# One quantization step instead of three behind each matmul group of the next slab's first feed-forward

## What was changed

`cpump` is called after each of the 32 groups of `a_finish`. It puts one step of `c_steps` there instead of up to three. The loop behind `a_finish` is as it was, and takes the steps that are left.

```diff
             cg = c_steps()
 
             def cpump():
-                for _ in range(3):
-                    if next(cg, "DONE") == "DONE":
-                        break
+                next(cg, "DONE")
             if g + 1 < NSL:
                 a_finish(g + 1, pump_fn=cpump)
             while next(cg, "DONE") != "DONE":
```

## What the kernel has to compute

```python
def ffn(x, weight):                       # called on a layer-normed x
    alpha = max(mean(|weight|), EPS)
    w_q = clip(round(weight / alpha), -1, 1)
    beta = max(max(|x|, axis=-1) / 127, EPS)
    x_q = clip(round(x / beta), -127, 127)
    return (x_q @ w_q.T) * alpha * beta

x = x + 0.5 * ffn(layernorm(x), W)        # first feed-forward
x = x + attn(layernorm(x), Wq, Wk, Wv, Wg, Wo, gamma, beta)   # gated linear attention, output projection
x = x + 0.5 * ffn(layernorm(x), W)        # second feed-forward, same weight
```

## Baseline

| | value |
|---|---|
| time, median of 2 runs | 8987.05 us (8940.33 to 9033.76) |
| the profiled execution's own time | 8939.39 us |
| its span, slowest core | 8937.8 us |
| spans of the eight cores | 8899.7 to 8937.8 us |
| busy: matmul (PE) | 4506.8 us, 50% of the span |
| busy: weight loads (PEld) | 2948.7 us, 33% |
| busy: VectorE (DVE) | 4349.8 us, 49% |
| busy: ScalarE (ACT) | 2449.6 us, 27% |
| mean granted TensorE clock, slowest core | 0.746 |
| chain that ended last | DVE 38%, PE 37%, DMA 10%, ACT 8%, issue 6% |

### Its profile

The page is one execution under the profiler, slowest core; times in us unless marked ns, Lnnn a source line. Parts: engine busy times, 40 slices in busy tenths (PEclk is TensorE's granted clock), DMA queues, the critical chain, the costliest instruction groups (busy, mean ns, idle before and its releaser), DMA issues.

```text
span 8937.8 us, 90738 instructions; the slowest of 8 cores (8899.7 to 8937.8 us)
## 1 busy us (share of the span) xinstructions
PE 4506.8 (50%) x30082; PEld 2948.7 (33%) x30210; DVE 4349.8 (49%) x5155; ACT 2449.6 (27%) x3840; POOL 218.7 (2%) x408
## 2 busy tenths in 40 slices
PE   0003743477245752467344772467524773447753
PEld 0002421363134521354133531344213631335342
DVE  5512256613855248432656138452575237562356
ACT  0211232213222232323323232223322233232312
POOL 1010000000000000000000000000000000000000
PEclk9999965689567875679656895678756895668866
DMA  6397410143012410243011520124102430114211
GB/s 198 113 299 199 116 36 10 52 132 99 0 38 77 122 57 0 57 109 108 20 37 39 132 85 0 48 83 113 50 0 62 114 108 11 38 48 127 71 38 57
DMA packets 956780, 693.85 MB, mean 78 GB/s; under 512 B 118656, under 2 KB 929664, under 8 KB 941984
## 3 DMA queue, kind: packets, MB, share of 16 engines
q1 hardware_dynamic: 923136, 520.15, 21.0%
q0 software_dynamic: 33184, 167.88, 6.2%
HBM read 620.84 MB, written 83.89 MB: 79 GB/s over the span
## 4 chain that ended last, share of the span: by engine, by line
DVE 38%; PE 37%; DMA 10%; ACT 8%; issue 6%; DVEq 1%; ACTq 0%; SPq 0%; POOL 0%; POOLq 0%
PE pj L217 34%; DVE uw L208 14%; DVE S L208 8%; DVE st L208 4%; ACT xqT L212 3%; DMA fat<-s_f 2%; ACT y L212 2%; DVE bq L208 2%; DVE mtile L208 2%; DVE mnx L208 2%; DVE qs L208 2%; PE pT L337 1%; DVE y L208 1%; DMA fat<-s_o 1%; DVE Asb L208 1%
## 5 line engine op out<-in xcount | busy, mean ns | idle before, releaser
L217 PE MATMUL pj<-fat,xqT 128*128 128x256 bf16 x12288 | 1574.3, 296 | 716.4 <-DVE x1b L208 310.0
L217 PE MATMUL pj<-xl2T,hw 128*128 128x512 bf16 x6016 | 1479.5, 411 | 354.9 <-ACT sg L212 282.7
L217 PEld LDWEIGHTS pj<-fat,xqT 128*128 128x128 bf16 x12288 | 1284.1, 105 | 1006.3 <-issue 771.7
L208 DVE SCALAR_TENSOR_TENSOR uw<-bq,uw 128x1024 f16<-128x1024 f16 (+1 forms) x704 | 1067.3, 1516 | 81.4 <-DVE uw L208 2.8
L217 PEld LDWEIGHTS pj<-xl2T,hw 128*128 128x128 bf16 x6144 | 632.7, 104 | 1164.2 <-issue 562.7
L208 DVE TENSOR_SCALAR gb<-gb 128x512 f32<-128x512 f32 x128 | 54.6, 427 | 1344.2 <-ACT gb L212 1344.2
L212 ACT ACTIVATE bq<-uw,bias 128x1024 f16<-128x1024 f16 x512 | 587.6, 1148 | 263.4 <-DVE uw L208 262.8
L217 PE MATMUL pj<-v,fat 32*128 32x128 bf16 x2048 | 302.7, 299 | 556.2 <-DVE S L208 556.2
L337 PE MATMUL pT<-identt,hw 128*128 128x128 bf16 x512 | 70.6, 290 | 933.8 <-DVE S L208 698.4
L217 PE MATMUL pj<-S,xqT 128*32 128x128 bf16 x512 | 107.3, 287 | 851.3 <-DVE S L208 604.0
L217 PE MATMUL pj<-fat,xl2T 128*128 128x256 bf16 x4096 | 468.7, 279 | 56.8 <-DMA fat<-s_v 54.8
(11 more groups left out here) (134 smaller groups left out, 4967.3 us busy)
## 6 DMA issues: line engine op xcount, KB each, us to landing
hw<-s_qkg SPq DMA_DIRECT2D x256, 768.0 KB, 6.6
fat<-s_f SPq DMA_DIRECT2D x256, 512.0 KB, 5.4
fat<-s_v SPq DMA_DIRECT2D x128, 512.0 KB, 5.4
fat<-s_o SPq DMA_DIRECT2D x128, 512.0 KB, 5.3
out<-ost POOLq DMA_DIRECT2D x256, 128.0 KB, 3.6
s_qkg<-y SPq DMA_DIRECT2D x48, 512.0 KB, 9.4
ost<-fw POOLq DMA_DIRECT2D x16, 1024.0 KB, 5.7
qs<-fw POOLq DMA_DIRECT2D x16, 1024.0 KB, 5.9
```

What stands on the lines that cost most here:

```text
L208: return p.emit("vector", lambda e, a=args, k=kw: getattr(e, meth)(*a, **k), inc="VD")
L217: e.matmul(o, l, r, start=s0, stop=s1, tile_position=t, skip_group_check=sk),
```

## Expected

VectorE was taken to bound the shared stage; 112 us to the last eviction plus a 37 us tail gave 149 instead of 172.5, 165 us saved over seven slabs off 8939: 8780 us, between 8720 and 8880 8 times in 10.

## On the chip

The edit saved 2.6% of the run time.

The ratio of the changed kernel's time to that of the kernel before is 0.974, with a 95% interval of 0.9666 to 0.9814: it is faster, and whether by more than 2% the interval leaves open. The lowest times are 8725.83 and 8936.23 us, and the two profiled executions took 8727.68 and 8939.39 us.

A forecast was written before the change was run, and what follows sets the result against it.

The forecast's parts named there:

- overlap: In the shared stage, matmul groups that ran alone hide under quantization steps; 149 us instead of 172.5, 165 us in all.
- the shared stage: Next slab's feed-forward matmuls beside present slab's quantization: 112 us first to last eviction where 154.8 stood; VectorE work about 108.
- The tail: After the last group: nine left-over steps, about 28 us, then tile 3's transposes and weight load; 37 us instead of 17.8.
- Slower by turns: Shared stage: group and step in turn, 220 us plus tail, +85 us a slab, 9530 us; over 2% slower 0.03.
- the reckoning by hidden groups: Two steps behind a group: 12 groups alone, then transposes and load; 167 us a stage instead of 173.4, 8895 us.

## Looking back

### Why the prediction was right, and which term was mis-sized

**The main cause is overlap, and it was forecast.** The prediction said that VectorE bounds the shared stage, that 40 quantization steps are 117 us of its work wherever they stand, and that one step behind every group instead of three behind the first 14 hides the matmul groups that ran alone after them. The traces show it: the stretch in which those groups ran alone, 29.42 us in the second slab and 29 to 31 in each of the seven, is gone, and VectorE's busy time is the same (4349.9 and 4349.8 us). A stage, from the first eviction of these groups to the second feed-forward's first matmul, took 173.4 us before and 144.0 after. With all 40 steps put among the groups and none left for the end, it takes 153.4 us. These 20.0 us are the part of the hidden groups. The sum for the second slab comes close: 29.4 us less 18 more evictions among the steps at 0.59 us with their gap, 10.6 us, make 18.8, and the steps themselves took about 1 us less (134.9 - 32 x 0.59 = 116.0 against 125.4 - 14 x 0.59 = 117.1), together about 20.

**The tail was sized rightly, but it is no cost.** The prediction put the left-over steps on the debit side, with the transposes of tiles 0 to 2 under them: 37 us after the last eviction where 17.8 us had stood. 38.1 us were measured. But the steps have to be done somewhere, and at the end they cover work of other engines. When none is left for the end, a stage is 9.4 us longer than in the changed kernel (8791.13 us in all); when the transposes of all tiles wait for the last tile, it is 8.4 us longer (8801.27 us). This is the rest of the gain: 20.0 + 9.4 = 29.4 us a slab.

**The term that was mis-sized is the shared stage.** The prediction reckoned 108 us of VectorE work, and then took 112 us, for groups that take 3.57 us at TensorE's lower clock. 106.05 us were measured, which is VectorE's own pace: TensorE was not at the lower clock. The mean granted clock was 0.96 in that stretch, most of it at the level of 2.4 GHz, and most groups took 1.91 us and were done before VectorE got to their evictions; before it was 0.62, partly at 1.2 GHz, with waits of about 5 to 7 us ahead of the groups. Now most waits are 1.35 to 2.42 us. The Trainium skill, "TensorE: Matmul & The Clock Gate", section "HAM oscillation — how this bites in real kernels", describes matmul bursts that start at the lower clock again because of the waits between them, which are waits for DMA there; the two traces agree for waits for evictions, 0.62 with the long waits and 0.96 with the short ones. So VectorE stayed the bound, and its own sum, 108 us, was nearer than the 112 that the prediction took. With 144.2 instead of 149 us, the second slab gained 28.4 us and not 23.5; over seven slabs 205.7 us were saved in this stage and not 165. The range of 8720 to 8880 us held the four lowest times (8725.83 to 8738.18 us), but only just, near its lower end. The forecast time, 8780 us, was 1.8% below the kernel before, and most of the chance, 0.61, stood on a change within 2%; the ratio is 0.974, and its interval, up to 0.9814, does not settle on which side of 2% the change lies.

**The clock is a companion, not the cause.** TensorE's busy time fell by 128.4 us, which could be read as the gain. With 12 matmul groups of no use added to the shared stage of the kernel before, its granted clock rose from 0.62 to 0.76, and the stretch that VectorE paces stayed at 125.48 us (125.38 before). TensorE is waiting there, so faster matmuls only wait longer. The stretch that the change removed had been granted 0.99 already. With none of the steps left for the end, the granted clock was 0.82 in the same stretch, and VectorE's 40 steps and 32 evictions took 134.9 us, against 134.3 in the changed kernel at 0.96. How far the clock helps one step behind every group stays open: at 3.57 us a group would have been about as long as a step with its eviction (3.4 us), by an estimate from the rows, and the changed order with the clock held low was not tried.

**Slower by turns did not happen.** The prediction's way to a slower kernel was that matmul group and step run in turn, 7.1 us a pair. The mean distance of two evictions was 106.05 / 31 = 3.4 us, no more than VectorE's step and eviction. With two steps behind a group, the kernel took 8912.06 us and 168.8 us a stage, between three steps (173.4 us) and one (144.0 us), and near the reckoning by hidden groups (167 us).

### What to carry to other kernels

When one engine has a fixed amount of work to interleave with another's groups, spread it so that the engine that is paced by it never runs alone: count the groups that stand after the last interleaved step, and price them at their own pace, less what their evictions cost the bounding engine. The Trainium skill, "Perfetto Trace Analysis", section "Optimization Strategy", says that regimes with different limits may gain by interleaving; here both kernels interleave, and the proportion alone was worth 29.4 us of a 173.4 us stage. Work that must be left over belongs where something independent can run under it, and its length after the last group is not its cost; and a higher TensorE clock in a stretch that VectorE paces should not be counted as time won until a run shows it.

### What the runs showed of the hardware that was not expected

TensorE was granted more clock where its waits were shorter: 0.96 on average in the stretch of the changed kernel in which it waited 1.35 to 2.42 us ahead of most groups of 16 matmuls, and 0.62 in the kernel before, where it waited 4.7 to 7.2 us ahead of most of them. With the 12 groups of no use in between it was 0.76. Whether the shorter waits or the added matmuls raised it, no run separates. It was 0.50 in the 38.12 us of the left-over steps, where nearly all of TensorE's work was transposes; the second feed-forward's first eviction then came 3.82 us after its first matmul, as in the kernel before (3.82 us, granted clock 0.64 ahead of it).
